# Shift and scale rows of a modulated transformer in one PSUM bank, with one copy and one pick, and a new order of steps at the stage boundaries

**Profile.** The page is one execution under the profiler, slowest core; times in us unless marked ns, Lnnn a source line. Parts: engine busy times, 40 slices in busy tenths (PEclk is TensorE's granted clock), DMA queues, the critical chain, the costliest instruction groups (busy, mean ns, idle before and its releaser), DMA issues.

```text
span 484.0 us, 6161 instructions; the slowest of 8 cores (479.2 to 484.0 us)
## 1 busy us (share of the span) xinstructions
PE 446.7 (92%) x2267; PEld 297.6 (61%) x2267; DVE 277.0 (57%) x359; ACT 200.2 (41%) x328; POOL 119.6 (25%) x119
## 2 busy tenths in 40 slices
PE   2879999999997999999999897989999789999996
PEld 0657663333465888888758674434336468888874
DVE  1267846757565954633545768786765266514225
ACT  1361135567526533423274234565673464102000
POOL 4230005113222500200137689642422100000000
PEclk9979999999999999999989989799999999999999
DMA  7778912536306193142052052366432624300002
GB/s 207 240 223 230 207 54 65 131 80 186 130 17 246 27 283 132 40 171 87 1 195 88 1 130 52 82 146 203 91 93 84 180 82 149 111 1 0 1 0 87
DMA packets 30806, 54.86 MB, mean 113 GB/s; under 512 B 3685, under 2 KB 4965, under 8 KB 30778
## 3 DMA queue, kind: packets, MB, share of 16 engines
q1 hardware_dynamic: 29770, 54.40, 39.5%
q10 hardware_dynamic: 1008, 0.08, 0.2%
HBM read 40.71 MB, written 1.05 MB: 86 GB/s over the span
## 4 chain that ended last, share of the span: by engine, by line
PE 67%; issue 14%; DVE 7%; ACT 4%; POOL 4%; POOLq 3%; DVEq 1%; ACTq 0%
PE psum L618 9%; PE psum L619 9%; PE psum L620 8%; PE psum L780 6%; PE psum L770 5%; PE psum L788 5%; PE psum L752 4%; DVE row_max L1119 3%; PE psum L644 3%; PE psum L646 3%; PE psum L645 3%; POOL sinv L1184 2%; PE psum L690 2%; PE psum L803 2%; PE psum L804 2%
## 5 line engine op out<-in xcount | busy, mean ns | idle before, releaser
L1119 DVE TENSOR_REDUCE row_max<-psum 128x2 f32<-128x1024 f32 x64 | 75.0, 1216 | 19.5 <-PE psum L752 19.5
L963 ACT ACTIVATE probs<-psum 128x512 f32<-128x512 f32 x128 | 66.1, 605 | 38.7 <-PE psum L770 38.7
L618 PE MATMUL psum<-h_high,w_high 128*128 128x512 f32 (+1 forms) x176 | 69.8, 397 | 3.0 <-DVE h_low L1095 3.0
L619 PE MATMUL psum<-h_low,w_high 128*128 128x512 f32 (+1 forms) x176 | 68.7, 390 | 0.0
L620 PE MATMUL psum<-h_high,w_low 128*128 128x512 f32 (+1 forms) x176 | 68.7, 390 | 0.0
L644 PE MATMUL psum<-stacks,qk 128*128 128x512 f32 (+1 forms) x108 | 42.4, 392 | 0.2 <-DVE stacks L476 0.2
L646 PE MATMUL psum<-stacks,qk 128*128 128x512 f32 (+1 forms) x108 | 42.1, 389 | 0.0
L645 PE MATMUL psum<-stacks,qk 128*128 128x512 f32 (+1 forms) x108 | 42.1, 389 | 0.0
L618 PEld LDWEIGHTS psum<-h_high,w_high 128*128 128x128 f32 (+1 forms) x176 | 32.7, 186 | 12.9 <-issue 4.0
L770 PE MATMUL psum<-stacks 98*128 98x512 f32 x128 | 40.2, 433 | 0.3 <-DVE row_max L1119 0.2
L770 PEld LDWEIGHTS psum<-stacks 98*128 98x128 f32 x128 | 22.1, 192 | 24.9 <-issue 14.8
(11 more groups left out here) (141 smaller groups left out, 737.9 us busy)
## 6 DMA issues: line engine op xcount, KB each, us to landing
raw<-in_mod SPq DMA_DIRECT2D x12, 1024.0 KB, 5.2
stacks<-qk SPq DMA_DIRECT2D x96, 128.0 KB, 2.4
raw<-in_a SPq DMA_DIRECT2D x6, 1024.0 KB, 6.7
raw<-in_down SPq DMA_DIRECT2D x6, 1024.0 KB, 6.5
raw<-in_qk SPq DMA_DIRECT2D x3, 1024.0 KB, 11.1
raw<-in_v SPq DMA_DIRECT2D x2, 1024.0 KB, 6.9
raw<-in_proj SPq DMA_DIRECT2D x2, 1024.0 KB, 7.9
raw<-in_g SPq DMA_DIRECT2D x2, 1024.0 KB, 5.2
```

The source lines that it names most:

```text
L618: pe.matmul(target, sh, mh, start=(i == 0), stop=False)
L619: pe.matmul(target, sh, ml, start=False, stop=False)
L963: act.activation(probs[:, kt % 2, h, :], bank[b], ACT.Exp, scale=SCALE).then_inc(*exped.post((l, g, kt, h)))
L1119: dve.tensor_reduce(row_max[:, g % 2, heads, qt], psum[:, b:b + 2, :], AX.X, ALU.max).then_inc(*max_read.post((l, g, qt, pair)))
```

**Old kernel.**

| quantity | value |
|---|---|
| time, median of 3 runs (lowest to highest) | 487.49 us (486.54 to 527.0) |
| the profiled execution's own time, and its span | 486.05 us, 484.0 us |
| TensorE busy (matmul) | 446.7 us, 92% |
| VectorE, ScalarE, GpSimd busy | 277.0, 200.2, 119.6 us |
| chain that ended last, by engine | PE 67%, issue 14%, DVE 7%, ACT 4%, POOL 4% |
| granted TensorE clock, mean of a core | 0.974 to 0.985 |

**Task.**

```python
mod = silu(c) @ w_ada + b_ada          # block 0; block 1: c @ ada_w.T + ada_b
shift_msa, scale_msa, gate_msa, shift_mlp, scale_mlp, gate_mlp = split(mod, 6)
h = ln(x) * (1 + scale_msa) + shift_msa            # block 1: rmsnorm with a weight
x = x + gate_msa * (attention(h) @ w_proj + b_proj)
h2 = ln(x) * (1 + scale_mlp) + shift_mlp
x = x + gate_mlp * (mlp(h2))                       # block 0: gelu; block 1: silu(.) * (.)
```

**Change tried.** The condition is now one column in a field of zeros, so that the shift product fills one row of each group of 32 in a bank, and the scale product is accumulated into the row beside it. One copy and one pick with two columns serve both, where there were two of each. The first of the four shift and scale pairs is treated so as well, and its shift pick no longer stands between the first turns. In `tail` the statistics of the last tile stand ahead of VectorE's and ScalarE's share of the modulation rows, and its application stands ahead of the copy of the gate row; the gate uses other banks.

```diff
-        rows = [("mod_rows", l, j, b + i) for i, j in enumerate((shift, scale, gate_of))]
-        copies = [("mod_copy", *r[1:]) for r in rows]
-        outs = [("mod_out", l, shift, b + 3), ("mod_out", l, scale, b), ("mod_out", l, gate_of, b + 1)]
+        rows = [("mod_rows", l, shift, b), ("mod_rows", l, scale, b), ("mod_rows", l, gate_of, b + 2)]
+        copies = [("mod_copy", l, scale, b), ("mod_copy", l, gate_of, b + 2)]
+        outs = [("mod_out", l, scale, b + 1), ("mod_out", l, gate_of, b + 3)]
         if stage == 1:
...
-                 product[3], apply[1], stats[2], turn[1], rows[0], rows[1], update[3], stats[3], apply[2], copies[0], turn[2],
-                 outs[0], copies[1], rows[2], outs[1], copies[2], ("occupy", 2, b + 2), apply[3], turn[3], outs[2],
-                 ("occupy", 3, b)]
+                 product[3], apply[1], stats[2], rows[0], rows[1], update[3], turn[1], apply[2], stats[3]]
         else:
-            s = [*product, update[0], stats[0], update[1], stats[1], update[2], apply[0], copies[0], turn[0], rows[0], rows[1],
-                 stats[2], update[3], apply[1], turn[1], outs[0], copies[1], apply[2], stats[3], turn[2], outs[1], rows[2],
-                 copies[2], apply[3], turn[3], outs[2], ("occupy", 3, b + 2)]
+            s = [*product, update[0], stats[0], update[1], stats[1], apply[0], update[2], stats[2], turn[0], rows[0], rows[1],
+                 update[3], apply[1], stats[3], turn[1]]
+            if stage == 0:
+                s += [copies[0], apply[2]]
+        s += [copies[0]] * (stage > 0) + [rows[2], outs[0]] + [apply[2]] * (stage == 2)
+        s += [turn[2], apply[3], copies[1], turn[3], outs[1], ("occupy", 3, b)]
...
-    s += [("mod_rows", 0, SHIFT_MSA, 4), ("mod_copy", 0, SHIFT_MSA, 4)] + [("apply", 0, t) for t in range(TT)]
+    s += [("mod_rows", 0, SHIFT_MSA, 4)] + [("apply", 0, t) for t in range(TT)]
     s += [("occupy", 6, 7), ("turn", 0, 0), ("chunk", FIRST, 0, "dve"), ("chunk", FIRST, 1, "dve"),
-          ("mod_out", 0, SHIFT_MSA, 6), ("turn", 0, 1), ("occupy", 2, 7), ("turn", 0, 2), ("turn", 0, 3), ("occupy", 2, 7),
-          ("mod_rows", 0, SCALE_MSA, 5), ("mod_copy", 0, SCALE_MSA, 5), ("mod_out", 0, SCALE_MSA, 7),
+          ("turn", 0, 1), ("occupy", 2, 7), ("turn", 0, 2), ("turn", 0, 3), ("occupy", 2, 7),
+          ("mod_rows", 0, SCALE_MSA, 4), ("mod_copy", 0, SCALE_MSA, 4), ("mod_out", 0, SCALE_MSA, 7),
...
+        def condition(l, j, c):
+
+            return cond_wide[:, l, c, 0:HD] if j in SCALES else cond_wide[:, l, c, 1:HD + 1]
+
...
-                    banks.claim(pe, b, mod_copied, (l, j))
+                    if j not in SCALES:
+                        banks.claim(pe, b, mod_copied, (l, j + 1 if j in SHIFTS else j))
...
-                        mm = pe.matmul(bank[b][HD * c:HD * (c + 1), :], cond_wide[:, l, c, :], w[:, c, :],
-                                       start=True, stop=True)
+                        mm = pe.matmul(bank[b][HD * c:HD * (c + 1), :], condition(l, j, c), w[:, c, :],
+                                       start=j not in SCALES, stop=j not in SHIFTS)
...
-                            mm = pe.matmul(bank[b][:, c:c + 1], row_of(l, j)[:, c * P:(c + 1) * P], pick[:, 0:1],
+                            mm = pe.matmul(bank[b][:, 2 * c:2 * c + 2], row_of(l, j)[:, c * P:(c + 1) * P], pick_two[:],
                                            start=True, stop=True)
...
+                elif kind == "conditions":
+                    dve.memset(cond_wide[:], 0.0).then_inc(*cleared.post("cond_wide"))
+                    dve.wait_ge(*consts.at("consts"))
+                    dve.tensor_reduce(pick_two[:], ident[:].rearrange("p (c m) -> p m c", m=HD)[:, 0:2, :], AX.X, ALU.add
+                                      ).then_inc(*two_ready.post("pick_two"))
```

More of the change, by code:

```diff
@@ L52 @@
 MODT = {SHIFT_MSA: 0, SCALE_MSA: 1, SHIFT_MLP: 2, SCALE_MLP: 3}
+SHIFTS, SCALES = (SHIFT_MSA, SHIFT_MLP), (SCALE_MSA, SCALE_MLP)
 class Signal:
@@ L345, in build_program @@
         cond = sb("cond", [P, DC])
-        cond_wide = sb("cond_wide", [P, 2, DC, HD])
+        cond_wide, pick_two = sb("cond_wide", [P, 2, DC, HD + 1]), sb("pick_two", [P, 2])
         row = sb("row", [P, 2, D])
@@ L382, in build_program @@
                                                       signal("last_done"))
+        cleared, two_ready = signal("cleared"), signal("two_ready")
         cond_ready, mod_copied, modulated = signal("cond_ready"), signal("mod_copied"), signal("modulated")
@@ L529, in build_program @@
         gate_bank = {x[1:3]: x[3] for x in steps if x[0] == "mod_out"}
-        mods_in_order = [x[1:3] for x in steps if x[0] == "mod_rows"]
+        mods_in_order = [x[1:3] for x in steps if x[0] == "mod_copy"]
+        def condition(l, j, c):
+            return cond_wide[:, l, c, 0:HD] if j in SCALES else cond_wide[:, l, c, 1:HD + 1]
         row_of = lambda l, j: row[:, mods_in_order.index((l, j)) % 2, :]
@@ L669, in _ @@
                     if j in MODT:
+                        if (l, j) == (0, SCALE_MSA):
+                            pe.wait_ge(*two_ready.at("pick_two"))
                         for c in range(DC):
-                            mm = pe.matmul(bank[b][:, c:c + 1], row_of(l, j)[:, c * P:(c + 1) * P], pick[:, 0:1],
+                            mm = pe.matmul(bank[b][:, 2 * c:2 * c + 2], row_of(l, j)[:, c * P:(c + 1) * P], pick_two[:],
                                            start=True, stop=True)
@@ L872, in _ @@
                     act.wait_ge(*cond_in.at("cond"))
+                    act.wait_ge(*cleared.at("cond_wide"))
                     for l, func in enumerate((ACT.Silu, ACT.Copy)):
-                        act.activation(cond_wide[:, l, :, :], cond[:].unsqueeze(2).to_broadcast([P, DC, HD]), func
+                        act.activation(cond_wide[:, l, :, 1:2], cond[:].unsqueeze(2), func
                                        ).then_inc(*cond_ready.post(l))
@@ L915, in _ @@
                         act.wait_ge(*turned.at((s, TT - 1)))
-                        act.wait_ge(*mod_done.at((l, shift)))
                         act.wait_ge(*mod_done.at((l, scale)))
@@ L1044, in _ @@
                     dve.wait_ge(*mod_picked.at((l, j)))
-                    if (l, j) == (0, SHIFT_MSA):
+                    if (l, j) == (0, SCALE_MSA):
                         dve.wait_ge(*tables_in.at("all"))
-                    target = modT[:, l, MODT[j], :]
-                    ins = dve.tensor_tensor(target, bank[b][:, 0:DC], b_ada[:, l, j, :], ALU.add)
-                    if j in (SCALE_MSA, SCALE_MLP):
+                    m, target = MODT[j], modT[:, l, MODT[j], :]
+                    dve.tensor_tensor(modT[:, l, m - 1:m + 1, :], bank[b][:, 0:2 * DC].rearrange("p (c k) -> p k c", k=2),
+                                      b_ada[:, l, j - 1:j + 1, :], ALU.add)
+                    dve.drain()
+                    ins = dve.tensor_scalar(target, target, 1.0, None, ALU.add)
+                    if l == 1:
                         dve.drain()
[L1051 to L1054, removed]
+                        ins = dve.tensor_tensor(target, target, norm_w[:, j // 3, :], ALU.mult)
                     ins.then_inc(*mod_done.post((l, j)))
```

**Forecast.** TensorE was taken to bound the stages (92% busy), waiting at the start and three boundaries. Savings of 1.9 + 3.0 + 2.3 + 0.8 = 8.0 us, with 0.5 kept back, gave 480.0 us, range 477.0 to 484.0.

**After the run.** New time over old: 0.9872, so faster.

The changed kernel took 480.47 us (median of 4 runs, 478.49 to 481.5). The ratio to the kernel before is 0.9872, with a 95% interval of 0.9844 to 0.9899: about 6 us faster. Some executions of a kernel come out about 3 to 8% slower than the rest: the ratios leave them out, and the medians 476.43, 476.89 and 482.82 us further down each include one, without which they would be 475.89, 476.19 and 482.77. The profiled execution's own time was 480.14 us, its longest span 478.1 us.

What follows compares the result with a forecast made beforehand.

Steps and rivals of the forecast that it cites:

- Behind block 0's attention: Boundary after block 0's attention: last statistics directly behind the update move the chain up 2.1 us, leaving 1.9 us saved.
- Behind block 1's attention: Boundary after block 1's attention: fourth turn, kept back by the gate row's copy, ends at 382.95 instead of 385.95, saving 3.0 us.
- The start: Kernel start: a pick of 1.71 us leaves the path between the first turns; half counted, 0.8 us saved.
- Between the blocks: Boundary between the blocks: row products move ahead of a turn; fourth turn ends at 246.3 instead of 248.66, saving 2.3 us.
- All of which should pass through: Whole kernel: the summed 8.0 us should all pass through, as the stages behind are in order and weights load early.
- The other side of the prediction: Four places: joint shift and scale arrive after the fourth turn, modulate waits about 1 us longer at each, 491 us.

**Why the prediction was partly right and partly wrong.**

The main cause of the gain is the order. At the boundaries behind the two attentions the last tile's statistics and apply no longer stand behind the additions and copies of the modulation rows, so the fourth transpose, and `modulate` with it, comes earlier. These boundaries fell from 8.81 to 6.67 us and from 9.23 to 5.95 us, 5.4 us in all, of about 6 us gained (ratio 0.9872, 0.9844 to 0.9899). With the new order alone and separate rows they fell to 6.72 and 6.72 us and the kernel took 482.18 us; with the joint row alone they took 8.80 and 7.69 us and it took 482.82 us. Of the 5.4 us the order alone gives 4.6, the joint row alone 1.5, all of it at the second. The two whole times are too close to rank the halves; what ranks them is these boundaries.

**Behind block 0's attention: right.** The step was that the last statistics, begun 2.1 us late behind the addition of the shift, would follow the update at once, and that 1.9 us would be left of it. Measured: 2.1.

**Behind block 1's attention: right.** The step was that TensorE would run from the row products to the last transpose nearly without a gap, which saves 3.0 us. Measured: 3.3. Here the joint row counts too: the order alone saves 2.5.

**The start: about right in size, not settled run by run.** The step was that a shift pick leaves the path between the first transposes; 0.8 us was counted. In the mean of the cores the first `modulate` came 0.9 us earlier, in the median 0.5. But it does not start when the fourth transpose ends, as the prediction had it for all places: it waits for the scale, 3.8 to 4.6 us behind that transpose before and 3.5 to 4.5 after. The first product of the kernel came at 25.1 us in the median of the 32 cores of four traces with the joint row, and at 26.0 in the 16 cores of two traces without it. It scatters from 23.7 to 28.5 us from core to core, so this is no more than a hint, and no run tried the start alone.

**Between the blocks: wrong.** 2.3 us were forecast, from the step that the first `modulate` starts when the fourth transpose ends. The transposes did move up as reckoned: they ended 7.5 us behind the last MLP product before, and 5.35 after. (The 2.3 us were read on a core whose fourth transpose took 1.12 us at the low clock; on another core it took 0.66.) But `modulate` also needs the scale, and the scale was not there. A GpSimd memset of 3.51 us, which fills two rows for the next attention, begins 3.42 us behind the last MLP product and ends at 6.93, before the change and after. Before, VectorE's addition of 1 to the scale came at 6.72 us, at the end of the memset, and took 0.23 us. The change moved the addition up to 4.70 us, into the middle of the memset; there it took 2.26 us and ended with it. In the four kernels in which this addition meets the memset, it began at 6.72, 5.59, 4.75 and 4.70 us and ended at 6.96 each time. `modulate` started 1.94 us behind the fourth transpose on every core, and the boundary gained 0.3 us.

With the memset made to wait for the scale, the addition took 0.17 us, the boundary 5.39 us and the kernel 476.43 us (ratio 0.9797, 0.9761 to 0.9833); with the memset left alone and the addition written as a tensor_tensor with a tile of ones it took 0.17 us in the middle of the memset, the boundary 5.39 us and the kernel 476.89. Either shows that the memset held this one instruction; the second, that it held it for its form. The Trainium skill, page "SBUF — State Buffer", section "Who interferes with whom", says that VectorE and GpSimd share a pair of SBUF ports which one instruction holds for its whole length, that tensor_scalar can use it, and that a tensor_tensor with two SBUF inputs does not contend with a GpSimd instruction that only writes. The traces agree: with the memset running the tensor_scalar took 2.26 us and the tensor_tensor 0.17. They also show tensor_scalars that read PSUM and were not held: two of them took 1.53 us beside the memset that was moved behind the scale, as they do elsewhere.

**"All of which should pass through": wrong for block 1's attention.** What was gained ahead of it was in part lost inside it: it grew from 127.96 to 129.45 us in the median of the cores, from 127.98 to 128.82 in their mean. The wait for the scale left TensorE idle for 3.07 us ahead of its first product (1.2 before on six of the eight cores), and right behind it the granted clock stood at half on 7 of 8 cores. From `modulate` to the first inverse root of this attention it took 10.5 us on all cores before, and 11.1 to 12.3 on these seven; on the one core without the low clock it took 10.52. That is 1.1 us more in the mean. In both kernels in which the addition was not held, TensorE's idle time was 1.2 us again, no core had the low clock there, the 10.5 us were back on all 16, and this attention took 128.0 us. So the loss goes with the wait for the scale, but how much of it is the low clock at the start is not shown: two of the seven cores took 126.9 and 127.1 us for the whole attention, less than before, and with the new order alone it took 129.5 us although seven of the cores kept the 10.5. Stretches of low clock farther on differ as well.

**The other side of the prediction** named a joint shift and scale that comes after the fourth transpose, for the reason that it needs both products, one later copy and one pick, at each of four places, ending at 491 us. At the start the scale was late before and after, and it came no later than before. At the boundaries a late scale did come, at one place, and for another reason: at all three, row, copy and pick were ready by the end of the fourth transpose or within 0.1 us of it.

In sum about 6 us were gained where 7.5 were forecast. In means over the cores the two boundaries behind the attentions and the start gave 0.3, 0.3 and 0.1 us more than reckoned, the boundary between the blocks gave 1.9 less, and the attention behind it took 0.8 back. That 480.47 us came so near the 480.0 forecast is luck in part: 0.5 us had been kept back without a named wait, and the forecast counted from 487.49 us, where ten later runs of the kernel before had a median of 486.05.

**What to carry to other kernels.**

When a chain of work is moved up, look at what it moves into: here a tiny VectorE instruction on the path moved up by 2.0 us, into a GpSimd fill that had stood there before and had cost next to nothing as long as the instruction came at its end. That cost 1.9 us there, and time in the stage behind it. A long GpSimd memset and a VectorE tensor_scalar from SBUF to SBUF, like these two, should not meet where the latter is waited for; a wait or another form of the same arithmetic parts them. Order steps at a boundary so that the last tile's chain stands ahead of everything that is needed only later: that alone gave 2.1 and 2.5 us at two boundaries, while one copy and one pick taken away in the old order gave nothing at the first of them and 1.5 us at the second, where they stood ahead of the gate row's copy and so of the last apply.

**What the runs showed that I had not expected.**

- An instruction of four numbers per partition took 2.26 us, because a memset of 3.51 us on another engine had begun 1.28 us ahead of it. In the kernel with the joint row and the old order it took 2.21 us too, at no cost: the last transpose ended later still, and the boundary took 7.55 us, as before.
- The clock behind that boundary: with 3.07 us of idle TensorE it stood at the low level on 7 of 8 cores, with 2.20 us (the new order alone) on 1 of 8, with 1.2 us (the two kernels without the held addition, and the joint row with the old order) on none of 24. In the kernel before, two of the eight cores went low 1.2 us ahead of `modulate`, and the 10.5 us to the first inverse root stood there all the same. Farther on in this attention there are other stretches of low clock, some 30 to 90 us behind the boundary, whose number differs from core to core and kernel to kernel; with the new order alone this attention took 129.5 us although only one core had the low clock at its start. What sets those stayed open.
